# Expert blocks started before the last batch is routed, with its routing placed among them

## What was changed

The two blocks of code become one (`run`), with the expert part in `make_experts`. A first table, computed in the last batch from the row counts of six batches, lists 16 full blocks; these run behind the last attend. Output projection, norm, routing and sending of the last batch are hooked between these 16 blocks; then a second table lists the other 24. The expert weights are loaded and split in the last batch's stages, into memory of the attention. The down product takes high and low weights side by side (256 columns) into one bank, with two adds behind it. The loops over blocks are unrolled. In every batch the centroid products go to the side bank, behind a wait for the exponentials, and the second half of the routing (`choose`) comes one stage later.

```diff
--- before.py
+++ after.py
@@ -298,6 +298,10 @@
         step(dve, nc.vector.scalar_tensor_tensor(
             out=dist[:, :, :].rearrange(flat), in0=bank[:, 0:TILES * NE], scalar=-2.0,
             in1=norms[:, :, :].rearrange(flat), op0=ALU.mult, op1=ALU.add), "route_step", at + 2)
+
+    def choose(dve, g):
+
...
+    turn = [area[0][:, 0, :], area[0][:, 1, :]]
+    hidden = [area[2][:, 0, :], area[2][:, 1, :]]
+    actT = [area[1][:, 0, :], area[1][:, 1, :]]
+    yb = area[3][:, 1, :]
...
+    TABLES = 3
+    PHASES = ((0, EARLY), (EARLY, COUNT))
+
+    def phase_of(j):
+        return PHASES[j >= EARLY]
...
+    def load_up(sp, e):
+        if e == 0:
+            sp.wait_ge(routing.base_ready, 2 * (LAST - 1))
+        sp.dma_start(up_raw(e), dram["up_w"][e]).then_inc(s["up_in"], 16)
+
+    def load_down(sp, half):
+
+        sp.wait_ge(s["up_lo_done"], 4 * half + 4)
+        sp.dma_start(down_raw(half), dram["down_w"].rearrange("e (c f) d -> f (e c) d", c=CH)
+                     [:, HALF * half:HALF * half + HALF, :]).then_inc(s["down_in"], 16)
...
+    def first_blocks(sp, regs):
+
+        sp.wait_ge(s["tables_ready"], TABLES)
+        sp.wait_ge(routing.sent_sem, 16 * TILES * (NB - 2))
+        load_starts(sp, regs[0], 0)
+        for j in range(RUN):
+            load_x(sp, regs[0], j)
+
+    def other_blocks(sp, regs, attended):
+        sp.wait_ge(*attended)
+        for j in range(RUN):
+            load_rest(sp, regs[0], j)
+        load_starts(sp, regs[1], RUN)
+        for j in range(RUN, EARLY):
...
+
+        sp.wait_ge(s["next_row_ready"], 1)
+        ends_at = [sp.alloc_register(f"end_of_expert{e}") for e in range(NE)]
+        sp.load(ends_at, next_row_int[0:1, 0:NE])
+        for e in range(NE):
+            at = sp.snap(ends_at[e], min_val=0, max_val=NE * bl.REGION_BLOCKS * P - P)
+            sp.dma_start(sorted_rows[bass.ds(at, P), :], filling[:, :]).then_inc(s["fill_out"], 16)
+        sp.wait_ge(s["tables_ready"], 2 * TABLES)
+        load_starts(sp, regs[0], EARLY)
+        sp.wait_ge(s["empty_out"], 16 * bl.EMPTY)
+        sp.wait_ge(s["fill_out"], 16 * NE)
+        routing.sent(sp, LAST)
+        for j in range(EARLY, EARLY + RUN):
+            load_x(sp, regs[0], j)
+        for first in range(EARLY, COUNT, RUN):
+            old, new = regs[first // RUN % 2], regs[1 - first // RUN % 2]
+            if first + RUN < COUNT:
...
+        def up(j):
+            if j % RUN == 0:
+                pe.wait_ge(s["tables_ready"], TABLES * (1 + (j >= EARLY)))
+                pe.load(places["up"], up_at[0:1, j:j + RUN])
+            pe.wait_ge(s["xbT_lo_done"], j + 1)
+            if j >= 2:
...
+            pe.matmul(out, xbT_lo[:, j % 2, :], up_hi[:, w], start=False, stop=True).then_inc(s["up_done"], 1)
+
+        def down_product(j):
+
+            if j % RUN == 0:
+                pe.load(places["down"], down_at[0:1, j:j + RUN])
+            first = place("down", j)
+            pe.wait_ge(s["act_lo_done"], j + 1)
+            if j >= 1:
+                pe.wait_ge(s["result_ready"], j)
+            if j == 0:
+                pe.wait_ge(s["down_lo_done"], 2)
+            for c in range(CH):
+                rows_c, both = slice(c * P, (c + 1) * P), 2 * c * P
+                for part in ("hi", "lo") if c == 0 else ("lo", "hi"):
+                    if part == "hi":
+                        mm = pe.matmul(yb[:, 0:2 * P], act_hi[:, j % 2, rows_c], down_rows[:, bass.ds(first + both, 2 * P)],
+                                       start=(c == 0), stop=(c == CH - 1))
+                    else:
+                        pe.matmul(yb[:, 0:P], act_lo[:, j % 2, rows_c], down_rows[:, bass.ds(first + both, P)],
+                                  start=False, stop=False)
+            mm.then_inc(s["down_done"], 1)
+
+        for j in range(COUNT):
+            first, end = phase_of(j)
+            if j == first and first:
+                transpose_block(pe, j)
+                transpose_block(pe, j + 1)
+            up(j)
+            if j > first:
+                transpose_hidden(pe, j - 1)
+            if j + 2 < end:
+                transpose_block(pe, j + 2)
+            if j - 2 >= first:
+                down_product(j - 2)
+            if j in hooks:
+                hooks[j]()
+            if j == end - 1:
+                transpose_hidden(pe, j)
+                down_product(j - 1)
+                down_product(j)
...
+    def tables(dve, phase):
+
...
+        first, end = PHASES[phase]
+        n = end - first
+        counts, behind, block = ends[0][:, PAD:PAD + NE], ends[3][:, PAD:PAD + NE], slice(first, end)
+        step(nc.vector.tensor_tensor(tokens[:, :], routing.next_row[:, :], routing.region[:, :], ALU.subtract))
+        if phase:
+            nc.vector.tensor_copy(next_row_int[:, :], routing.next_row[:, :]).then_inc(s["next_row_ready"], 1)
+        step(nc.vector.tensor_scalar(tokens[:, :], tokens[:, :], 1.0 / P, None, ALU.mult))
+        step(nc.vector.tensor_tensor(over[:, :, :], along_tile(tokens[:, :], bl.TOKEN_TILES),
+                                     across(block_no[:, 1 - phase:1 - phase + bl.TOKEN_TILES], NE),
+                                     ALU.is_gt if phase else ALU.is_ge))
...
+        if not phase:
+            step(nc.vector.tensor_tensor(done[:, 0:NE], behind, counts, ALU.subtract))
+            step(nc.vector.tensor_scalar(done[:, 0:NE], done[:, 0:NE], -1.0, float(EARLY), ALU.mult, ALU.add))
+            step(nc.vector.tensor_scalar(done[:, 0:NE], done[:, 0:NE], 0.0, None, ALU.max))
+            step(nc.vector.tensor_tensor(done[:, 0:NE], done[:, 0:NE], counts, ALU.min))
+
...
+
+        def result(j):
+            u = j % RUN
+            dve.wait_ge(s_rest[u], 16 * (j // RUN) + 16)
+            dve.wait_ge(s["down_done"], j + 1)
+            nc.vector.tensor_tensor(rest[:, u, 0:D], rest[:, u, 0:D], yb[:, 0:D], ALU.add).then_inc(s["half_ready"], 1)
+            dve.wait_ge(s["half_ready"], j + 1)
+            nc.vector.tensor_tensor(rest[:, u, 0:D], rest[:, u, 0:D], yb[:, D:2 * D], ALU.add
+                                    ).then_inc(s["result_ready"], 1)
+
...
+            if j in hooks:
+                hooks[j]()
+        for u in range(RUN):
+            pool.wait_ge(s_out[u], 16 * (COUNT // RUN))
...
+                    if last and i < 4:
+                        experts.load_up(sp, 2 * i)
+                        experts.load_up(sp, 2 * i + 1)
+                    if last and 1 < i < 6:
+                        experts.fill_empty(sp, 2 * i - 4)
+                        experts.fill_empty(sp, 2 * i - 3)
+                    if last and i == 7:
+                        experts.load_down(sp, 0)
+                        experts.load_down(sp, 1)
+                    if last and i == 6:
+                        experts.first_blocks(sp, regs)
                     if first and i < 3:
...
+            def out_project(out, pairs, ready):
+
+
+                for p in pairs:
                     pe.wait_ge(*ready(p))
                     mm = pe.matmul(out, wp[:, p, :], out_T[:, p, :], start=(p == 0), stop=(p == PAIRS - 1))
-                mm.then_inc(s["out_done"], 1)
+                if p == PAIRS - 1:
+                    mm.then_inc(s["out_done"], 1)
 
             def transpose_out(out, bb):
...
+                    elif i == 6:
+                        if not first:
+                            pe.wait_ge(*routing.bank_read("dots", b - 1))
+                    else:
...
+                    if not first and i == 5:
+                        pe.wait_ge(s["exp_done"], 32 * b + 4 * i + 4)
+                        routing.centroid_products(pe, SIDE, rowT, b - 1)
...
             last_denominators(area[1][:, 1, :], [prob_sums[:, 1], probs[:, 1, :, 3, :]])
+            experts.transpose_block(pe, 0)
+            experts.transpose_block(pe, 1)
             pe.wait_ge(*routing.bank_read("places", LAST - 1))
             pe.wait_ge(*routing.bank_read("totals", LAST - 1))
-            attend(W0, 7, LAST)
-            out_project(area[0][:, 0, :], LAST, lambda p: (s["scaled"], 4 * LAST + 1 + p // 2) if p < 6
-                        else (s["last_scaled"], p - 5))
-            transpose_out(area[2][:, 0, :], LAST)
+            out_project(W0, range(6), lambda p: (s["scaled"], 4 * LAST + 1 + p // 2))
+            pe.wait_ge(s["last_scaled"], 1)
+            attend(W1, 7, LAST)
+            experts.products(pe, {
+                0: lambda: out_project(W0, (6, 7), lambda p: (s["last_scaled"], p - 5)),
+                2: lambda: transpose_out(W0, LAST),
+                8: lambda: routing.transpose_rows(pe, W0, LAST),
+                10: lambda: routing.centroid_products(pe, W0, rowT, LAST),
+                12: lambda: routing.places(pe, W0[:, 0:32], W0[:, 64:72], LAST),
+            })
 
...
+                    if last and i == 6:
+                        for e in range(4, 8):
+                            experts.up_high(act, e)
...
```

(126 more changed lines are left out.)

601 lines of the change are left out of this document (261 added, 340 removed).

## The program it belongs to

```python
def attn(query, Wq, Wk, Wv, Wp, bp):          # query (8, 512, 128), 16 heads of 64
    q = einsum('bnd,hde->bhne', query, Wq) / sqrt(64)
    k = einsum('bmd,hde->bhme', query, Wk)
    v = einsum('bmd,hde->bhme', query, Wv)
    attn = softmax(einsum('bhne,bhme->bhnm', q, k), axis=-1)
    out = swapaxes(einsum('bhnm,bhme->bnhe', attn, v), -1, -2).reshape(B, N, E * H)
    return dot(out, Wp) + bp

def ffn(x, scale, centroids, up_w, down_w):   # up_w (8, 128, 512), down_w (8, 256, 128)
    xn = x * scale * rsqrt(mean(x ** 2, -1) + 1e-6)
    ids = argmin(dist2(xn, centroids), axis=-1)
    out = zeros_like(x)
    for e in range(8):
        a, g = split(einsum('bsd,dh->bsh', xn, up_w[e]), 2, axis=-1)
        y = einsum('bsh,hd->bsd', a * silu(g), down_w[e])
        out = where((ids == e)[..., None], y, out)
    return out + x

x = x + attn(layernorm(x), ...)
x = x + ffn(layernorm(x), ...)
```

## Where the time went without the edit

| | |
|---|---|
| median of 3 runs | 990.36 us (989.2 to 993.14) |
| profiled execution, its own time | 990.92 us |
| span of its profile | 989.2 us |
| PE busy | 912.9 us, 92% |
| DVE busy | 639.9 us, 65% |
| ACT busy | 499.5 us, 50% |
| POOL busy | 670.7 us, 68% |

### Profiler output for the unedited kernel

The page is one execution under the profiler, slowest core; times in us unless marked ns, Lnnn a source line. Parts: engine busy times, 40 slices in busy tenths (PEclk is TensorE's granted clock), DMA queues, the critical chain, the costliest instruction groups (busy, mean ns, idle before and its releaser), DMA issues. The chain is left out here.

```text
span 989.2 us, 16440 instructions
## 1 busy us (share of the span) xinstructions
PE 912.9 (92%) x5284; PEld 545.2 (55%) x5285; DVE 639.9 (65%) x1054; ACT 499.5 (50%) x788; POOL 670.7 (68%) x416
## 2 busy tenths in 40 slices
PE   4989999999999999999999999999999999924996
PEld 2645555655555555555555556555555555313885
DVE  4685647776577748773877477765777477453664
ACT  3545546655375546553655466554755465142442
POOL 3677666868587758776777768685877586533665
PEclk9999999999999999999999999999999999955998
DMA  4411110101010101010100110010011010154341
GB/s 74 105 39 23 23 24 23 23 23 44 22 22 22 44 1 31 13 44 22 22 22 22 44 22 22 22 44 22 22 22 44 2 27 19 43 186 107 101 107 34
DMA packets 68960, 39.08 MB, mean 40 GB/s; under 512 B 40241, under 2 KB 57781, under 8 KB 68928
## 3 DMA queue, kind: packets, MB, share of 16 engines
q1 hardware_dynamic: 61984, 31.31, 13.3%
q0 software_dynamic: 2816, 6.32, 1.9%
q10 hardware_dynamic: 4128, 1.05, 0.6%
HBM read 29.45 MB, written 9.19 MB: 39 GB/s over the span
## 5 line engine op out<-in xcount | busy, mean ns | idle before, releaser
L1031 POOL TENSOR_TENSOR prob_sums<-prob_sums,probs 128x1024 f32<-128x1024 f32 x127 | 302.2, 2379 | 12.0
L797 ACT ACTIVATE probs<-logits 128x1024 f32<-128x1024 f32 x256 | 262.5, 1026 | 78.5 <-PE logits L587 55.2
L1027 POOL TENSOR_TENSOR prob_sums<-probs 128x1024 f32<-128x1024 f32 x64 | 152.0, 2376 | 206.3 <-ACT probs L797 198.3
L904 DVE TENSOR_REDUCE negmax<-logits 128x2 fp32r<-128x1024 f32 x193 | 231.3, 1213 | 56.1 <-PE logits L570 54.5
L598 PE MATMUL W<-probs,V 128*64 128x512 f32 x1024 | 233.8, 598 | 0.0
L909 DVE COPY V<-logits 128x512 f32<-128x512 f32 x62 | 42.7, 689 | 148.9 <-PE logits L562 148.8
L598 PEld LDWEIGHTS W<-probs,V 128*64 128x64 f32 x1024 | 68.4, 136 | 124.5 <-issue 118.3
L802 ACT ACTIVATE out_T<-W 128x512 f32<-128x512 f32 x62 | 37.1, 598 | 166.8 <-PE W L598 166.3
L581 PE MATMUL logits<-q_hi,k_hi 64*128 64x512 f32 x512 | 109.5, 423 | 6.0 <-DVE k_lo L899 3.3
L587 PE MATMUL logits<-shift,one_row 64*128 64x512 f32 x512 | 103.0, 398 | 3.2 <-DMA shift<-negmax 3.1
L581 PE MATMUL logits<-q_hi,k_lo 64*128 64x512 f32 x512 | 102.2, 394 | 0.0
(11 more groups left out here) (234 smaller groups left out, 1429.5 us busy)
## 6 DMA issues: line engine op xcount, KB each, us to landing
rden_rows<-rden_rows_dram SPq DMA_DIRECT2D x62, 256.0 KB, 4.0
rest<-sorted_rows_dram SPq DMA_DIRECT2D x40, 64.5 KB, 1.9
xb<-sorted_rows_dram SPq DMA_DIRECT2D x40, 64.0 KB, 1.9
sorted_rows_dram<-filling SPq DMA_DIRECT2D x16, 128.5 KB, 3.5
x_all<-in_x SPq DMA_DIRECT2D x8, 256.0 KB, 3.7
shift<-negmax SPq DMA_DIRECT2D x128, 2.0 KB, 2.0
up_raw<-in_up_w SPq DMA_DIRECT2D x1, 2048.0 KB, 9.5
den<-den_rows SPq DMA_DIRECT2D x124, 2.0 KB
```

The costliest lines, as they stand in the source:

```text
L797: nc.scalar.activation(probs[:, p % 2, :, u, :], logits_area(u)[:, :, :], ACT.Exp, scale=0.125).then_inc(s["exp_done"], 1)
L904: nc.vector.tensor_reduce(negmax[:, p % 2, :, j], maxima_area(j, head)[:, :, :], AX.X, ALU.max, negate=True).then_inc(s["max_done"], 1)
L1027: nc.gpsimd.tensor_tensor(total, probs[:, p % 2, :, 0, :], probs[:, p % 2, :, 1, :], ALU.add).then_inc(s["sums_step"], 1)
L1031: nc.gpsimd.tensor_tensor(total, total, probs[:, p % 2, :, u, :], ALU.add).then_inc(s["sums_step"], 1)
```

## On the chip

Change in run time: -0.61%.

The changed kernel took 984.97 us (median of 9 runs, 980.6 to 986.59), the kernel before 990.36 us (median of 9, 987.9 to 993.14): ratio 0.9939, 95% interval 0.9918 to 0.9961. It is faster by 5.4 us, where 22 us were forecast. The profiled execution has a span of 983.2 us.

A forecast was written before the change was run, and what follows sets the result against it. Bounds: TensorE's 9.0 us of waits for distances in the middle batches, a serial chain from last attend to first expert block at the end. Overlap gives end at 969; minus 8 waits, plus 5 last-batch work, plus 2 clock: 968 us, range 952 to 986.

The forecast's parts named there:

- most of the 9.0 us should go: minus 8: Middle batches: centroid products in a side bank remove most of TensorE's seven waits for distances, 9.0 us in all: minus 8.
- Block 0 near 864: End of the last batch: the last attend follows six of eight output products, so the first expert block starts near 864.
- the 5 us: Last batch: plus 5 us for tables, weight splits and 2 MB of loads squeezed into it.
- Block 16 at 49 us behind block 0: First 16 blocks: thirteen blocks (24 us) and 10 us of routing put row numbers at 898; 15 us later block 16, at 913.
- The 24 blocks and the tail, 55.7 us and 2 for the clock: After block 16: 85.8 us less 16 blocks at 1.88 leaves 55.7; plus 2 for a clock sinking between the groups.
- The clock as a way to the other side: First 16 blocks at 1.2 GHz, 3.3 us each; end near 987, not faster by 0.5%; within 0.5% at 0.04, slower 0.04.

## Afterwards

### Why the direction was right and the size wrong

**What caused the measured outcome.** Two effects of opposite sign. The overlap gives about 12 us: from the first output product of the last batch to the end, the span is 207.3 us (983.2 - 775.92) instead of 219.4 (989.2 - 769.77), and with the overlap kept and the looped batches' routing put back the kernel took 975.4 us, 0.9837 of the kernel before. The moved routing takes half of it away: the last batch starts 6.2 us later than before. VectorE's five choosing steps, which pick each token's expert, went ahead of the split of the next batch's input, to a place where two sums of GpSimd run beside them. In five of the six looped batches two of the three steps with two SBUF inputs took 1.4 and 2.0 us there instead of 0.19, the split came 4 us late and TensorE waited 2.1 us, so that the period was 105.6 us instead of 105.0. In the sixth all three took 1.4 to 2.4 us, TensorE waited 4.45 us and then ran at a granted clock of 0.53 for 5 us, mostly at 1.2 GHz, and that batch alone took 109.8 us. In all TensorE waits 15.1 us. With only these steps moved to the end of their stage the wait is gone, the batch period falls to 103.6 us, and the kernel takes 971.6 us, 0.9784 of the kernel before, against 0.9939 with the steps in place.

**The failed step: "most of the 9.0 us should go: minus 8".** The prediction counted the removed wait for the distances and not where the second half of the routing went. That wait did go, but by the first output product of the last batch the changed kernel was 6.2 us behind instead of 8 ahead: 14 of the 15 us by which the span missed. The removed wait was worth what was forecast, as the kernel with the steps at the end of the stage shows: it reaches that mark at 761.7 us, 762 being the forecast. What was missing was the cost of the steps' new place. The profile of the kernel before had it in view. There the same steps took 0.19 us in all eight batches, with no sum beside them, but another small routing step of the same 128x32 shape did run beside a sum and took 1.70 us, and a cast of 128x4 behind it 2.00 us:

```profile
747.40 1.70 DVE L333 TENSOR_TENSOR mine<-place,chosen 128x32 f32<-128x32 f32 x1
...
749.54 2.00 DVE L338 CAST row_of<-row_f 128x4 int32<-128x4 f32 x1
...
746.69 4.81 POOL L1031 TENSOR_TENSOR prob_sums<-prob_sums,probs 128x1024 f32<-128x1024 f32 x2
```

POOL was 68% busy, mostly with sums of 2.4 us, so any new place had to be read against POOL's row.

**The mechanism** is shown by one kernel. With GpSimd's sums of one head pair cut to 8 columns, which leaves their denominators incomplete, and VectorE's order untouched, the kernel took 964.5 us in one run, the five steps took 1.1 us instead of 4.1 to 6.4 and the waits went. Beside full sums, VectorE's reductions (one input) kept their 0.18 us and its splits of 512 columns out of PSUM their 0.68 us. What grew were the steps with two SBUF inputs, and also two kinds of one-input step that stay in SBUF: the cast of 128x4 above, and a scalar step of the norms, 128x8, with 2.4 us instead of 0.23. The Trainium skill, page "SBUF — State Buffer", section "Who interferes with whom", says that a VectorE instruction with two SBUF inputs contends with a GpSimd instruction that reads SBUF, that the shared ports are an exclusive lock, and that `tensor_reduce` never contends on this chip. By that rule, the traces agree: 0.19 us for the reductions, 1.37 to 2.39 us for the steps that were caught, each as long as what was left of POOL's operation. The steps of this kind that kept their 0.19 us stood where one operation of POOL gave way to the next, or where POOL was idle.

**Block 0 near 864, before the shift of the batches.** Right, in part by luck. From the first output product of the last batch to block 0 the forecast had 99.2 us (with 5 us for tables, splits and loads), and 100.3 were measured. But the 5 us were not what was paid for: VectorE's splits of the up weights took 2.5 us at the median instead of 0.68, again beside GpSimd's sums, and TensorE waited 5.3 us for the choosing steps behind them. With the routing put back where it was, so that the choosing steps come one stage earlier, that wait was gone and this stretch took 96.6 us; with the sums of one head pair cut to 8 columns it took 92.9 us.

**Block 16 at 49 us behind block 0.** Right: 48.3 us. Of these, 32.9 lie between block 0 and the last batch's row numbers (876.17 to 909.07; 34 were forecast) and 15.4 behind them (15 were forecast). So 16 blocks, 30 us of work at 1.88 us, took 18 us more than in a plain run, because routing, norm and the second table of the last batch lie between them. That was in the sum and is why 16 blocks moved into the idle stretch gave only 12 us: the serial routing chain did not vanish, it was stretched over the blocks.

**The 24 blocks and the tail, 55.7 us and 2 for the clock.** 58.7 us measured, 1 us off. The clock did fall between the groups (0.72 in 924 to 930 us). The prediction left the wider down product and the second add out as equal; the add cost 0.12 us a block, as a kernel without it showed (a block every 1.76 us instead of 1.88). In the kernel before, this stretch took 53.5 us (935.69 to 989.2): 41.3 from block 16 to block 39, where the changed kernel needs 43.2, and 12.2 behind the start of block 39 instead of 15.5. So these blocks became a little slower, not equal. What made the tail longer stays open; no run isolates it.

**The clock as a way to the other side.** The prediction's way to a slower kernel was that the first 16 blocks run at 1.2 GHz. It did not come: in 872 to 882 us, where the first blocks start, TensorE was busy 9.4 of 10 us at the full 2.4 GHz, with the products of the last attend right ahead of them (872.58 to 876.2 us). The clock fell where it was not looked for, to 0.53 in 742 to 747 us, behind the 4.45 us wait inside the attention. Nine matmuls started every 0.43 us there instead of every 0.23, an estimated 2 us lost; behind the waits of 2.1 us it stayed at 1.00. It also fell to 0.59 in 855 to 860 us, with the 5.3 us wait for the choosing steps of the last batch.

### What to carry to other kernels

A wait that a change removes is only half of it: for every instruction that moves, look at what stands behind it in the new place on the same in-order engine, and at what the other engines do at that moment. A VectorE step with two SBUF inputs that takes 0.19 us alone can take 2.4 us beside a long GpSimd sum, and several in a chain of such steps can pay; put them where GpSimd idles or behind the work that others wait for. The cheapest warning is in the trace one already has: small steps of one shape whose shortest and longest durations lie ten times apart, as 0.17 and 2.15 us for that cast in the kernel before. When the profile says "issue" for a wait that recurs once per batch, read the program's waits ahead of that line and find the operand that ended last.

### What the runs showed of the hardware that was not expected

How much a chain of small VectorE steps pays beside two GpSimd operations is not fixed, though the program is the same. In five looped batches the middle step took 0.19 us at the change from one sum to the next, and only its neighbours were held (1.37 and 2.00 us). In the sixth the same step, placed alike to within 0.01 us in the rows (736.79 us, the start of the second sum), took 2.39 us, as long as that whole sum, and the step behind it 2.12 us. In the kernel with one add left out, whose attention is the same code, five batches went the first way; in the fourth the middle step took 2.39 us and the last one 0.19:

```profile
525.97 2.39 DVE L308 TENSOR_TENSOR near<-near,rank 128x32 f32<-128x32 f32 x1
528.40 0.19 DVE L309 TENSOR_REDUCE first<-near 128x4 f32<-128x32 f32 x1
528.62 0.19 DVE L310 TENSOR_TENSOR chosen<-near,first 128x32 bf16<-128x32 f32 x1
```

TensorE's wait was 2.1 us in the first kind, 4.45 and 2.5 us in the other two. Whether the last step is held follows from the rows: in that fourth batch GpSimd stood idle from 528.3 to 529.3 us, in the sixth batch of the changed kernel its next operation followed at once (739.17 us). What decides whether the middle step slips in the rows do not show.

The duration in the trace includes the time held up, so it shows as busy and not as a wait: VectorE's busy time rose from 639.9 to 687.0 us. With the same 1126 instructions and only the five steps moved to the end of their stage it was 664.1, so about 23 of the 47 us of rise were steps held up.
